# First Toeplitz source split over two DMA queues, eight extra transposes on TensorE, two weight scalings moved

### What is the reference?

```python
K = 2.0 * einsum('hn,hnl->hl', Ct, exp(dtA[:, :, None] * arange(512))).real
x = x + where(pos < length1, causal_conv(x, K) + x * D, 0)     # long convolution
x = x + x * sigmoid(conv5(masked_mean(x)))                     # gate of each channel
wg = (weight + delta) / exp(scale_log)                         # quantised to a codebook
x = x + x @ (codebook[searchsorted(thresholds, wg)] * exp(scale_log) + delta).T
x = x + einsum('bct,bcd->bdt', x, W[cond])                     # 32x32 matrix per sequence
```

### What was edited?

The first transfer into `hank` becomes two of one channel each: the first channel stays on the queue of SyncE, the second is issued by ScalarE on its own queue, after it has issued the second write to `kpad`. ScalarE then scales two slices of the weight, not three, before the turning of the first pair, and two, not one, behind it. TensorE gets eight transposes of data that it has already transposed, with results that are not read, between the products of the `sel` matrices (L938) and the product of the slots (L941).

```diff
@@ block.sync
-                sp.dma_start(hank[:, i % NSLOT, :, :], hankel_rows(i)).then_inc(in_hank[i % NSLOT], 16)
+                if i == 0:
+                    sp.dma_start(hank[:, 0, 0, :], hankel_rows(0)[:, 0, :]).then_inc(S["first_hank"], 16)
+                else:
+                    sp.dma_start(hank[:, i % NSLOT, :, :], hankel_rows(i)).then_inc(in_hank[i % NSLOT], 16)
@@ block.scalar
-            for t in range(3):
-                normalised(t)
+            act.wait_ge(S["pad_written"], 16)
+            act.wait_ge(k_written[0], 16)
+            act.dma_start(hank[:, 0, 1, :], hankel_rows(0)[:, 1, :]).then_inc(in_hank[0], 16)
+            normalised(0)
+            normalised(1)
...
             for i in range(NPAIR):
-                act.wait_ge(in_hank[i % NSLOT], 16 * (i // NSLOT + 1))
+                if i:
+                    act.wait_ge(in_hank[i % NSLOT], 16 * (i // NSLOT + 1))
...
                 if i == 0:
+                    act.wait_ge(S["first_hank"], 16)
                     a.copy(toep[:, 0, 0, :], hank[:, 0, 0, ::-1]).then_inc(S["turned_first"], 1)
+                    act.wait_ge(in_hank[0], 16)
                     a.copy(toep[:, 0, 1, :], hank[:, 0, 1, ::-1]).then_inc(S["turned"], 1)
+                    normalised(2)
                     normalised(3)
@@ block.tensor, between L938 and L939
+            for b in range(4):
+                pe.wait_ge(xt_sb[b], NG // 4)
+            for b in range(2):
+                for c in range(NC):
+                    m.transpose(psC[b][:, c * P:(c + 1) * P], xrows[:, NG - 1, c * P:(c + 1) * P], ident[:, :])
```

More of the change, by code:

```diff
@@ L176, in cond_resid_kernel @@
             "drow_ready pad_written k_written tanh_in tanh_done trig_in trig_done params params_T "
-            "abs_done inv_ready coef_chain sq_chain sinV_in sinU_in sin_done kfac kfac_v k_done ksb_ready scale_ready raw_ready "
+            "abs_done inv_ready coef_chain sq_chain first_hank sinV_in sinU_in sin_done kfac kfac_v k_done ksb_ready scale_ready raw_ready "
             "lbT_done lbT_sb delta_done delta_sb dlt_ready sel_oh sel_done sel_sb sel_written sel_loaded "
```

### What does the profiler show before the change?

How to read it: one execution, slowest core, us unless ns; L and a number is a source line. 1 busy time by engine, 2 the same in 40 slices (tenths; PEclk the granted TensorE clock), 3 DMA queues, 4 the chain that set the end, 5 groups by cost and what they waited for, 6 DMA issues and landing times.

```text
span 143.0 us, 2092 instructions
## 1 busy us (share of the span) xinstructions
PE 125.5 (88%) x707; PEld 104.1 (73%) x707; DVE 110.6 (77%) x244; ACT 66.7 (47%) x116; POOL 36.8 (26%) x56
## 2 busy tenths in 40 slices
PE   0077999449799999999999799999999999999991
PEld 0056627344299999999999688888888888888890
DVE  2399999999999999999756999959555555573351
ACT  1229699515996574639996610071111111111131
POOL 7020897004007554619833600000000000000000
PEclk9999995995569999999999999999999999999999
DMA  0799962004959789592600000000112211133323
GB/s 6 194 314 387 383 244 108 0 8 127 321 205 346 261 269 222 179 276 80 228 10 0 0 0 5 0 0 0 73 73 73 78 73 73 73 147 147 147 78 147
DMA packets 14588, 19.14 MB, mean 134 GB/s; under 512 B 5570, under 2 KB 5730, under 8 KB 14578
## 3 DMA queue, kind: packets, MB, share of 16 engines
q1 hardware_dynamic: 13020, 18.83, 39.6%
q10 hardware_dynamic: 1558, 0.18, 0.9%
HBM read 14.47 MB, written 4.54 MB: 133 GB/s over the span
## 4 chain that ended last, share of the span: by engine, by line
PE 72%; DVE 16%; ACT 3%; DMA 3%; issue 2%; ACTq 1%; DVEq 0%
PE psC L971 27%; PE psC L983 10%; PE psC L986 10%; PE psC L991 10%; DMA cb<-in_condB_codebook_dram 3%; ACT nrm L412 2%; DVE sq L621 2%; DVE ex L497 2%; PE psX L1007 1%; PE psB L930 1%; PE psX L1004 1%; PE psX L1005 1%; DVE pm L497 1%; DVE fU L497 1%; DVE magV L621 1%
## 5 line engine op out<-in xcount | busy, mean ns | idle before, releaser
L971 PE MATMUL psC<-xT,toep 128*128 128x256 f32 (+1 forms) x248 | 39.4, 321 | 1.0 <-ACT toep L449 1.0
L971 PEld LDWEIGHTS psC<-xT,toep 128*128 128x128 f32 x248 | 37.4, 197 | 3.1 <-issue 1.3
L844 DVE SCALAR_TENSOR_TENSOR y_lo<-psC,gate,y_hi 128x512 fp32r<-128x512 f32 (+1 forms) x16 | 11.5, 716 | 18.1 <-ACT y_hi L478 18.1
L478 ACT ACTIVATE y_hi<-psC,gate 128x512 fp32r<-128x512 f32 (+1 forms) x16 | 10.3, 663 | 31.7 <-PE psC L991 12.0
L983 PE MATMUL psC<-mt_hi,x_hi 128*128 128x512 f32 (+1 forms) x64 | 21.7, 381 | 0.7 <-ACT x_hi L429 0.7
L986 PE MATMUL psC<-mt_lo,x_hi 128*128 128x512 f32 (+1 forms) x64 | 21.9, 382 | 0.0
L453 ACT COPY toep<-hank 128x1024 f32<-128x1024 f32 x15 | 15.5, 1042 | 3.9 <-PE psC L971 3.7
L991 PE MATMUL psC<-mt_hi,x_lo 128*128 128x512 f32 (+1 forms) x64 | 16.0, 378 | 0.0
L983 PEld LDWEIGHTS psC<-mt_hi,x_hi 128*128 128x128 f32 x64 | 11.9, 188 | 3.3 <-ACT x_hi L429 0.9
L986 PEld LDWEIGHTS psC<-mt_lo,x_hi 128*128 128x128 f32 x64 | 11.9, 188 | 2.6
L726 DVE COPY_PREDICATED xT<-keep,psC 128x512 f32<-128x512 int32 x15 | 10.7, 724 | 4.0 <-PE psC L971 3.8
(11 more groups left out here) (229 smaller groups left out, 195.1 us busy)
## 6 DMA issues: line engine op xcount, KB each, us to landing
hank<-kpad SPq DMA_DIRECT2D x16, 512.0 KB, 4.0
xrows<-in_x_dram SPq DMA_DIRECT2D x16, 256.0 KB, 5.5
out_dram<-osb SPq DMA_DIRECT2D x8, 256.0 KB, 2.1
out_dram<-quant SPq DMA_DIRECT2D x8, 256.0 KB, 2.0
w_in<-in_L_cond_weight_dram SPq DMA_DIRECT2D x1, 1024.0 KB, 8.8
wsel_dram<-wsel SPq DMA_DIRECT2D x1, 256.0 KB, 5.1
wrows<-wsel_dram SPq DMA_DIRECT2D x4, 64.0 KB, 3.2
lb<-in_L_cond_lora_B_dram SPq DMA_DIRECT2D x1, 128.0 KB, 4.7
```

Source lines behind the costliest of these rows:

```text
L478: a.activation(y_hi[:, g % 4, part], y_bank(g, step)[:, part], ACT.Copy, scale=gate[:, g:g + 1]).then_inc(S["y_hi_sb"], 1)
L844: v.scalar_tensor_tensor(y_lo[:, g % 4, part], y_bank(g, step)[:, part], gate[:, g:g + 1], y_hi[:, g % 4, part].bitcast(F32), ALU.mult, AL ...
L971: last = m.matmul(conv_bank(i, j)[:, o:o + n], toep[:, i % NSLOT, j, d * P:(d + 1) * P], xh[:, 0:n // GB, :], start=(d == 0), stop=(d == N ...
```

### What were the times without the change?

| What | Value |
|---|---|
| Median of 3 runs | 146.07 us (145.46 to 146.17) |
| Profiled execution, its own time | 145.19 us |
| Span of the profile | 143.0 us |
| TensorE matmul busy | 125.5 us (88%) |
| VectorE busy | 110.6 us (77%) |
| ScalarE busy | 66.7 us (47%) |
| Mean granted TensorE clock | 0.952 |

### Faster or slower?

Run time went up by 1.1%.

| | before | after |
|---|---|---|
| Median (18 runs each) | 145.97 us | 147.70 us |
| Ratio, undisturbed runs | | 1.0107, 95% interval 1.0077 to 1.0136 |
| Profiled execution, its own time | 145.19 us | 148.82 us |
| Span | 143.0 us | 146.8 us |
| Mean granted TensorE clock | 0.952 | 0.93 |

The change made the kernel 1.07% slower, about 1.6 us. All ratios compare undisturbed executions alone: those more than 1.5% above the fastest of their kernel are left out, the slowest of them one of 317 us of the kernel with only the transfer split. The profiled execution after is 1.1 us above its own median, so the order of events is read from it, but not the size of the loss.

A forecast was written before the change was run, and what follows sets the result against it. Bound: TensorE's convolution from 38.71 us, by its start, its clock and ScalarE's feeding. Terms: -0.2 us with the early clock, +0.5 without, about +0.1 expected; forecast 146.2 us, range 145.2 to 147.0.

The forecast's parts named there:

- the second channel land near 38.4 us: ScalarE's one-channel transfer: issued near 34.6 us and landing near 38.4, estimated from 3.3 to 4.1 us.
- forecast 0.6 and 2.5: On ScalarE before the second pair's turning: 0.6 us for turning the second channel, 2.5 us for two scalings.
- the second pair's turning at 41.5 us: On ScalarE, the second pair's turning moves from 40.17-41.2 us to 41.5-42.5.
- The first channel was to be turned 0.8 us earlier: On ScalarE, the first channel is turned some 0.8 us earlier, which TensorE can't use.
- the end of the first pair near 41.5 us with an early clock: First convolution pair: ends near 41.5 us instead of 42.6 if the transposes bring the clock's rise to about 39.
- the prediction's own start near 39.9: Convolution on TensorE: transposes end near 39.1 us, then the slots' product (0.79 us) moves the start from 38.71 to 39.9.
- the forecast of +0.1 us: Whole kernel: -0.2 us with the early clock, +0.5 us without it, about +0.1 us expected.
- its only term on that side: First convolution pair: if the clock still rises at 41.75 us, it ends near 43.1, 0.5 us late.
- the prediction had 1 us: VectorE's quantising starts 1 us late.
- the merge at 57.58 us: VectorE's merge, needed by the ninth pair at about 59.4 us, has slack for the 1 us late quantising.
- delay the convolution's start by 1.2 us: Eight transposes take about 2.2 us at half clock; the convolution's start moves from 38.71 us to about 39.9.
- might bring the clock's rise forward: TensorE's clock rises near 41.75 us; the transposes may bring that to about 39, for at most 0.2 us gain.

### Why was the prediction wrong, and what made the kernel slower?

**The main cause.** The changed kernel is 1.07% slower because the second channel of the first pair lands too late on ScalarE's queue, and because two scalings stand between its turning and the turning of the second pair. The transfer was issued at 34.51 us behind a 32 KB write of 272 small packets, and shared the DMA engines with SyncE's 512 KB transfers. It landed at 40.48 us, 6.0 us later. ScalarE then turned it, scaled two slices (2.44 us), and turned the second pair from 43.37 us, where it had been 40.17; TensorE had to wait for that, and VectorE waited 2.2 us for the scaled weight. With both one-channel transfers on SyncE's queue, and all else as changed, the kernel took 0.9963 of the time before; with the read issued ahead of that write, still on ScalarE's queue, 0.9952.

**The step that failed is the size of one term.** The prediction let the second channel land near 38.4 us, 3.8 us after its issue, from the shortest and the median of seven 512 KB transfers on SyncE's queue (3.3 and 4.1 us). It landed at 40.48 us, 6.0 us after its issue and 2.1 us later than forecast. The longest of those seven, 6.2 us, was left out without a reason, and it was the nearest case: in the kernel before, the transfers issued at 33.0, 33.4 and 34.0 us, each beside the ones ahead of it, took 3.9, 5.2 and 6.2 us, and those of 3.3 and 4.1 us were issued from 39 us on. The rest of the chain was sized well: turning 0.62, two scalings 2.44 (forecast 0.6 and 2.5). The prediction had the second pair's turning at 41.5 us; with 2.1 us more that is 43.6, and it was 43.37.

Two more steps fell. The first channel was to be turned 0.8 us earlier; counted from the start of the second copy into `ksb` it was turned 0.3 us earlier (4.3 us behind it, 4.6 before), since it landed only then. And the end of the first pair near 41.5 us with an early clock does not follow from the prediction's own start near 39.9: a pair takes 2.35 us at full clock, which gives about 42. That the forecast of +0.1 us has the sign of the result is luck, as its only term on that side was a delay by the transposes that the changed kernel does not show.

**The loss fits that turning.** The runs' starts are best compared from the start of the second `ksb` copy. Before, the first pair of the convolution starts at 38.71 us and runs at half clock until about 41.75 us; at full clock a pair takes 2.35 us, so it ends near 42.6 us, 9.2 us behind the copy. Turning one pair takes 1.05 us, so a turning that starts within 8.1 us of the copy is in time.

| Kernel | Second pair's turning, us after the second `ksb` copy started | Beyond 8.1 | Measured ratio |
|---|---|---|---|
| before | 6.79 | - | 1 |
| transposes alone | 6.77 | - | 0.9895 |
| moved scaling alone | 7.65 | - | 0.9970 |
| changed, both transfers on SyncE's queue | 7.66 | - | 0.9963 |
| changed, read ahead of the write | 8.02 | - | 0.9952 |
| changed, second pair's transfer held back | 8.65 | 0.5 us | 1.0034 (0.5 us) |
| split over two queues alone | 8.75 | 0.6 us | 1.0045 (0.7 us) |
| changed | 9.90 | 1.8 us | 1.0107 (1.6 us) |
| changed, without the transposes | 9.95 | 1.8 us | 1.0110 (1.6 us) |

The lateness beyond 8.1 us gives the loss against the kernel before to within 0.2 us, in four kernels; the intervals of the ratios are wider than that (0.4 to 0.8 us to either side). Against the two kernels that keep the whole change but for the queue or the order of issue (0.9963 and 0.9952), the changed one lost 2.1 and 2.3 us. It also shows why the parts do not add up: the moved scaling alone is free, since its 1.2 us fit the slack, but behind a late transfer each scaling counts in full.

**A second way to the loss is not separated.** The scaled slices also release VectorE's first quantising pass, and its merges follow the passes. Counted from the `ksb` copy, that pass started at 7.14 us before and at 10.10 us in the changed kernel, 3.0 us late where the prediction had 1 us. The prediction looked at the merge at 57.58 us, which had slack; the merge of the seventh pair had less (timeline of the kernel before, and below it the step of the chain of waits behind the eleventh pair):

```profile
40.52 1.29 DVE L747 TENSOR_SCALAR msk<-nrm,slots 128x2048 int32<-128x2048 f32 x1
...
63.07 0.71 DVE L726 COPY_PREDICATED xT<-keep,psC 128x512 f32<-128x512 int32 x1
...
66.85 0.44 PE psX L948 x4
```

It ended near 63.8 us, and the eleventh pair, which needs it, started near 64.4 (an estimate: a pair of 2.4 us ahead of 66.85). With the moved scaling alone and with both transfers on SyncE's queue, the first pass started 0.7 and 0.8 us later than before, and TensorE waited 0.4 and 0.3 us for that merge. In the profiled execution of the changed kernel it did not wait for VectorE, but its clock was at half for longer there; whether it does in the faster executions no trace shows. It is not the whole account: with the second pair's transfer held back the pass started at 7.5 us and the kernel took 1.0034, with the read ahead of the write at 8.2 us and it took 0.9952. Both ways begin at the late landing and the two scalings behind it.

**The transposes.** The prediction held that they would delay the convolution's start by 1.2 us and might bring the clock's rise forward. In the kernel with them alone the start moved by 0.8 us; in the profile of the changed kernel it did not move (5.1 us behind the copy, 5.3 before), since the selection products ran partly at full clock there (2.35 us, 3.67 before) and the transposes fell into the wait. An earlier rise was not seen in general: the granted clock was 0.50 when the convolution started, and rose 3.0 us later before, and after 3.9 to 4.2 us in three kernels with transposes (the transposes alone, the one with both transfers on SyncE's queue, the one with the read ahead). In one, with the second pair's transfer held back, it rose after 1.8 us, and in the changed kernel after 9.9 us. Taking them out of the changed kernel left its ratio at 1.011. That they made the kernel faster by 1% when added alone, over six runs, is not explained.

**The clock is not the main cause.** In the profiled execution after, it stayed at half until 48.4 us; the 3.9 us from 44.45 us on would have taken 2.0 at full clock, which fits an execution above its median. But six executions of the changed kernel with a mean granted clock of 0.964 or 0.965 took 146.6 to 147.9 us, where ten of the kernel before at 0.964, run beside the experiments, took 144.8 to 146.0. A part is open: in the profiles of the three kernels whose second channel landed late the clock rose at 44.5, 48.4 and 48.7 us, in the six others at 40.5 to 43.3. Whether the late channel also holds the clock down was not tested.

**Why the transfer was late.** From 36 to 38 us ScalarE's queue sent 248 packets with 0.03 MB and SyncE's 230 packets with 0.44 MB: nearly the same number of packets from either queue. A large one held an engine for 0.13 us on average (an estimate: 90.5% of 16 engines' 2 us, over 230), so the small ones of the write went no faster than the large ones beside them. The read's 0.26 MB moved from 38 us. The Trainium skill, in "DMA: Bandwidth & Descriptors", section "Queues, rings and completion order", says that each DMA engine goes round its queues and switches only between packets; the 248 against 230 packets agree. The section "Issuing engines are not separate DMA queues" of the same page of the Trainium skill says that issuing on several engines saves only issue time; here it cost time, the kernel became 1.07% slower. Neither condition alone gave the 6.0 us: behind the write but with the large transfers held back, the read landed in 3.3 us; ahead of the write but beside them, in 5.1 us. Of the 1.9 us by which the data came sooner in that last kernel, half is the earlier issue, so the wait for the write in the queue itself accounts for about 0.9 us; the 5.1 us that are left, against 3.3 us with little beside the read, came with the sharing of the engines.

### What carries over to other kernels?

A transfer that the critical path waits for should not be issued behind a write of many small packets on the same queue while a second queue is busy with large ones: here the write's 248 packets took as long as 230 large ones. Estimate its landing from what is in flight at that moment, not from the median of transfers issued at other times; where a row gives a minimum, a median and a maximum, find out which of them was issued under your conditions. Work put behind a wait is free only while the data is early; once it is late, all of that work adds to the delay, so put the next critical copy first.

### Not expected of the hardware

- A 256 KB transfer took 3.2 to 6.0 us to land, in kernels that differ in what was in flight. Half the bytes did not land sooner as a rule: as the first transfer on SyncE's queue 256 KB took 3.2 to 4.6 us in four kernels (3.9 in the changed one), and the 512 KB of the kernel before took 3.9.
- The stretch at half clock in front of the convolution varied between executions with nearly the same work: 10.2 us before (31.5 to 41.75 us), 13.7 us with the transposes alone (29.0 to 42.7) and in the changed kernel (34.7 to 48.4), 6.8 us with both transfers on SyncE's queue (36.0 to 42.8). TensorE was busy for most of it, with the small products of the convolution kernels, the selection products, transposes and the first pairs.
